# Indirect gathers for the last sequence's input and indirect scatters for the first sequence's output

**Profiler page.** The page is one execution under the profiler, slowest core; times in us unless marked ns, Lnnn a source line. Parts: engine busy times, 40 slices in busy tenths (PEclk is TensorE's granted clock), DMA queues, the critical chain, the costliest instruction groups (busy, mean ns, idle before and its releaser), DMA issues.

```text
span 469.2 us, 10398 instructions
## 1 busy us (share of the span) xinstructions
PE 439.5 (94%) x3624; PEld 299.3 (64%) x3624; DVE 396.6 (85%) x1064; ACT 343.0 (73%) x655; POOL 344.1 (73%) x409
## 2 busy tenths in 40 slices
PE   4997999999899999978999998999999999999996
PEld 4754668788466666545646765576658665766664
DVE  2999899686898888899899989999989867478665
ACT  1698886755989787865798478967995776668552
POOL 2754478999665798689868996799979774477552
PEclk9998999999999999999999999999999999999999
DMA  7300101000310000000000000000000000000000
GB/s 231 116 2 28 41 0 36 2 2 6 116 54 2 2 1 1 1 2 1 1 2 1 0 2 2 1 1 1 1 18 9 1 1 22 2 1 2 24 2 22
DMA packets 7635, 8.98 MB, mean 19 GB/s; under 512 B 800, under 2 KB 5408, under 8 KB 7584
## 3 DMA queue, kind: packets, MB, share of 16 engines
q1 hardware_dynamic: 5328, 7.24, 5.0%
q10 hardware_dynamic: 2256, 1.08, 0.8%
HBM read 7.27 MB, written 1.05 MB: 18 GB/s over the span
## 4 chain that ended last, share of the span: by engine, by line
PE 68%; DVE 11%; issue 7%; ACT 6%; POOL 3%; DMA 2%; SPq 1%; DVEq 0%; POOLq 0%; ACTq 0%
PE bank L1678 11%; PE bank L1679 11%; PE bank L1682 11%; PE bank L1705 6%; PE bank L1707 6%; PE bank L1706 6%; PE bank L1835 3%; DVE x L2139 2%; DMA moe_raw<-in_moe 2%; PE bank L1221 2%; DVE b_hid L2113 2%; PE bank L1712 1%; PE bank L1253 1%; PE bank L1755 1%; ACT b_silu L1893 1%
## 5 line engine op out<-in xcount | busy, mean ns | idle before, releaser
L2411 POOL TENSOR_TENSOR b_hid_lo<-b_hid,b_hid_hi 128x512 f16<-128x512 f32 x143 | 171.3, 1210 | 47.4 <-ACT b_hid_hi L1900 45.4
L1893 ACT ACTIVATE b_silu<-bank 128x512 f32<-128x512 f32 x144 | 85.8, 597 | 47.4 <-PE bank L1682 46.8
L2113 DVE SCALAR_TENSOR_TENSOR b_hid<-bank,b_silu 128x512 f32<-128x512 f32 x144 | 97.4, 685 | 27.2 <-ACT b_silu L1893 18.2
L1678 PE MATMUL bank<-x_hi,wsplit 128*128 128x512 f16 x284 | 107.7, 379 | 3.2 <-DVE b_hid L2113 2.9
L1682 PE MATMUL bank<-x_lo,wsplit 128*128 128x512 f16 x284 | 107.6, 379 | 0.0
L1679 PE MATMUL bank<-x_hi,wsplit 128*128 128x512 f16 x284 | 107.6, 379 | 0.0
L1705 PE MATMUL bank<-wsplit,b_hid_hi 128*128 128x128 f16 x576 | 100.1, 219 | 4.7 <-DVE x L2139 4.5
L1900 ACT CAST b_hid_hi<-b_hid 128x512 f16<-128x512 f32 x144 | 88.1, 612 | 19.3 <-DVE b_hid L2113 18.3
L1707 PE MATMUL bank<-wsplit,b_hid_lo 128*128 128x128 f16 x576 | 100.1, 219 | 0.0
L1706 PE MATMUL bank<-wsplit,b_hid_hi 128*128 128x128 f16 x576 | 100.1, 219 | 0.0
L2139 DVE SCALAR_TENSOR_TENSOR x<-bank,b_w_branch,x 128x128 f32<-128x128 f32 x256 | 71.5, 340 | 8.0 <-PE bank L1707 7.7
(11 more groups left out here) (278 smaller groups left out, 880.7 us busy)
## 6 DMA issues: line engine op xcount, KB each, us to landing
moe_raw<-in_moe SPq DMA_DIRECT2D x9, 384.0 KB, 3.3
x<-in_x ACTq DMA_DIRECT2D x4, 256.0 KB, 9.7
normT<-in_xT SPq DMA_DIRECT2D x4, 256.0 KB, 6.4
out<-x SPq DMA_DIRECT2D x3, 256.0 KB, 2.3
wzx<-in_wzx SPq DMA_DIRECT2D x1, 386.0 KB, 8.7
b_w_rkvo<-in_w_rkvo SPq DMA_DIRECT2D x1, 256.0 KB, 3.0
b_w_fk<-in_w_fk SPq DMA_DIRECT2D x1, 256.0 KB, 2.9
b_w_fv<-in_w_fv SPq DMA_DIRECT2D x1, 256.0 KB, 4.0
```

What stands on the lines that cost most here:

```text
L1678: nc.tensor.matmul(dst, hi, x_hi[:, q % 2, :], start=True, stop=False)
L1893: nc.scalar.activation(silu[:, 2 * (u % 2) + blk, :], gate_ps[blk][:, :], ACT.Silu, scale=GU_UNSCALE).then_inc(silu_ready, 1)
L2113: nc.vector.scalar_tensor_tensor(hid[:, 2 * (u % 2) + blk, :], up_ps[blk][:, :], GU_UNSCALE * H_SCALE, silu[:, 2 * (u % 2) + blk, :], ALU. ...
L2411: nc.gpsimd.tensor_tensor(hid_lo[:, slot, :], hid[:, 2 * (u % 2) + blk, :], hid_hi[:, slot, :], ALU.subtract).then_inc(lo_ready, 1)
```

**Starting point.**

- median time of 2 runs: 470.24 us (468.99 to 471.49)
- span of the profiled execution: 469.2 us
- TensorE (PE) busy: 439.5 us, 94%
- VectorE (DVE) busy: 396.6 us, 85%
- GpSimd (POOL) busy: 344.1 us, 73%
- ScalarE (ACT) busy: 343.0 us, 73%
- load of one sequence of `x`, ACT's queue, 256 KB: 9.7 us median from issue to landing, x4
- store of one sequence of `out`, SyncE's queue, 256 KB: 2.3 us median from issue to landing, x3

**Computes.**

```python
h = rmsnorm(apply_rope(layernorm(x) @ Wq.T) + x)   # x: (4, 512, 128) float32
...
out = x + mixture_of_experts(layernorm(x))          # out: (4, 512, 128) float32
```

**Modification.** ACT no longer loads the last sequence. POOL, once it has filled its constants, makes a table of row numbers with an iota and gathers the last sequence's four tiles, 128 rows each, by that table. At unit 49, place 0, POOL scatters the first sequence's four finished tiles to `out` by the same table, and SyncE no longer stores that sequence. DVE waits for the gathers where it reads the last sequence, and the kernel's end waits for the scatters.

```diff
--- before.py
+++ after.py
@@ -41,6 +41,7 @@
 ACT = mybir.ActivationFunctionType
 F32 = mybir.dt.float32
 F16 = mybir.dt.float16
+U32 = mybir.dt.uint32
 BF16 = mybir.dt.bfloat16
 AX_X = mybir.AxisListType.X
 
@@ -94,12 +95,14 @@
     core.ones = sb("ones", [P, P])
     core.mhalf = sb("mhalf", [P, TILES])
     core.router_w = sb("router_w", [P, EXPERTS])
+    core.token_no = sb("token_no", [P, TILES], U32)
     core.router_s = sb("router_s", [P, 2, EXPERTS], F16)
 
     core.wsplit = sb("wsplit", [P, BRANCHES, 6, FFN], F16)
     core.moe_w_in = [ctx.enter_context(nc.semaphore(f"moe_w_in{e}")) for e in range(BRANCHES)]
     core.cols_in = ctx.enter_context(nc.semaphore("cols_in"))
     core.consts_ready = ctx.enter_context(nc.semaphore("consts_ready"))
+    core.rows_moved = ctx.enter_context(nc.semaphore("rows_moved"))
     core.gate_made = ctx.enter_context(nc.semaphore("gate_made"))
     core.up_made = ctx.enter_context(nc.semaphore("up_made"))
 
@@ -212,7 +215,7 @@
 
         x_in = [sem(f"x_in{s}") for s in range(SEQS)]
         xT_in = [sem("xT_in0")] + x_in[1:]
-        x_landed = [16] + [32] * (SEQS - 1)
+        x_landed = [16] + [32] * (SEQS - 2) + [16]
         wq_made, wq_ready = sem("wq_made"), sem("wq_c")
         wq_in, wzx_in, rope_in = sem("wq_in"), sem("wzx_in"), sem("rope_in")
         veps_ready, xn_turned = sem("veps"), sem("xn_turned")
@@ -397,7 +400,16 @@
                 link(nc.gpsimd.tensor_tensor(ln.nbias[:, tiles], ln.mv[:, tiles, 0], ln.rstd[:, tiles], ALU.mult))
                 link(nc.gpsimd.tensor_scalar(ln.nbias[:, tiles], ln.nbias[:, tiles], -1.0, 0.0, ALU.mult, ALU.add))
 
+            def gather_x(s):
+                link(nc.gpsimd.iota(core.token_no[:], pattern=[[P, TILES]], base=0, channel_multiplier=1))
+                rows = io["x"].rearrange("s t d -> (s t) d")
+                for i in range(TPS * s, TPS * (s + 1)):
+                    nc.gpsimd.indirect_dma_start(
+                        out=x[:, i, :], out_offset=None, in_=rows,
+                        in_offset=bass.IndirectOffsetOnAxis(ap=core.token_no[:, i:i + 1], axis=0)).then_inc(core.rows_moved, 16)
+
             fill_constants()
+            gather_x(SEQS - 1)
             add_q(0)
             add_q(1)
             rsqrt_var(0)
@@ -518,6 +530,8 @@
 
             def statistics(s):
                 dve.wait_ge(x_in[s], x_landed[s])
+                if s == SEQS - 1:
+                    dve.wait_ge(core.rows_moved, 16 * TPS)
                 for i in range(TPS * s, TPS * (s + 1)):
                     last = nc.vector.bn_stats(stats[:, i, :], x[:, i, :])
                 link(last)
@@ -838,7 +854,7 @@
             def load_x():
                 xr = io["x"].rearrange("s (c p) d -> s p c d", p=P)
                 act.dma_start(rope[:], io["rope"]).then_inc(rope_in, 16)
-                for s in range(SEQS):
+                for s in range(SEQS - 1):
                     act.dma_start(x[:, TPS * s:TPS * (s + 1), :], xr[s]).then_inc(x_in[s], 16)
 
             def copy_hT(s):
@@ -2476,8 +2492,18 @@
                 pool.wait_ge(cT_ready, s + 1)
                 nc.gpsimd.tensor_tensor(dif[:], hcT[:, 1:SEQ + 1], hcT[:, 0:SEQ], ALU.subtract).then_inc(dif_ready, 1)
 
+            def scatter_out(s):
+                pool.wait_ge(added, (SEQS + s + 1) * BRANCHES)
+                rows = io["out"].rearrange("s t d -> (s t) d")
+                for i in range(TPS * s, TPS * (s + 1)):
+                    nc.gpsimd.indirect_dma_start(
+                        out=rows, out_offset=bass.IndirectOffsetOnAxis(ap=core.token_no[:, i:i + 1], axis=0),
+                        in_=x[:, i, :], in_offset=None).then_inc(core.rows_moved, 16)
+
             def beside(u, place):
                 here = u, place
+                if here == (49, 0):
+                    scatter_out(0)
                 for q in range(7):
                     if here == ((4, 2), (16, 0), (25, 0), (35, 0), (43, 0), (51, 1), (61, 1))[q]:
                         low_x(q + 1)
@@ -2549,13 +2575,14 @@
                 sp.wait_ge(split_lo, e - MOE_RING - FRONT_SPLITS + 1)
                 sp.dma_start(core.moe_raw[:, e % MOE_RING], io["moe"][e]).then_inc(core.moe_w_in[e], 16)
             dst = io["out"].rearrange("s (c p) d -> s p c d", p=P)
-            for s in range(SEQS - 1):
+            for s in range(1, SEQS - 1):
                 sp.wait_ge(added, (SEQS + s + 1) * BRANCHES)
                 sp.dma_start(dst[s], x[:, of_seq(s), :]).then_inc(stored, 16)
             for c in range(TPS):
                 sp.wait_ge(added, UNITS + c)
                 sp.dma_start(dst[SEQS - 1][:, c, :], x[:, TPS * (SEQS - 1) + c, :]).then_inc(stored, 16)
-            sp.wait_ge(stored, 16 * (SEQS - 1 + TPS))
+            sp.wait_ge(stored, 16 * (SEQS - 2 + TPS))
+            sp.wait_ge(core.rows_moved, 32 * TPS)
 
 
 class Shared:
```

**After the run.** The kernel now needs 0.83% more time.

The changed kernel takes 473.47 us (median of 2 runs, 473.35 to 473.58) against 470.24 us. The ratio is 1.0083, 95% interval 1.0058 to 1.0108: slower by some 0.8%, within 2%. The profiled execution has a span of 471.8 us.

A forecast was written before the change was run, and what follows sets the result against it. The prediction took TensorE to bound the kernel almost everywhere (busy 439.5 of 469.2 us). It added 3.3 us lost at unit 49 and 0.7 us for normalisation and statistics to 470.24, giving 474.2 us, range 470.5 to 480.5.

The forecast's parts named there:

- The head would be free: At the head, iota and four gathers take some 5.5 us within POOL's 8.05 us idle gap; no wait expected.
- An indirect transfer would hold POOL 1.2 us: On POOL, each indirect transfer was estimated at 1.2 us, so the four scatters push POOL back 4.8 us.
- TensorE would lose 3.3 us in front of the down product of unit 49: At unit 49, POOL's 4.8 us delay less 1.03 us of waiting and 0.5 us of slack costs TensorE 3.3 us.
- The normalisation and the statistics behind POOL's additions would add 0.7 us: Behind POOL's additions, ACT's normalisation and the statistics may add 0.7 us.
- TensorE would get nothing back: After unit 49, TensorE is saturated, so it recovers none of the 3.3 us lost.
- The sum: Whole kernel: 470.24 us plus 3.3 us lost by TensorE plus 0.7 us for normalisation and statistics gives 474.2 us.
- The way to over 2%: At 2.8 us per transfer, scatters hold POOL 11.2 us, TensorE loses 9.7: about 483 us; chance slower by over 2% 0.15.

The follow-up runs named there:

- five additions: Kernel before, with POOL held at unit 49, place 0, by four 128x512 additions and one 128x320, no indirect transfers: 474.23 us, ratio 1.0091.
- The four additions of 128x512: Kernel before, with four float32 additions into an unread tile on POOL at unit 49, place 0, no indirect transfers: 472.06 us, ratio 1.0058.

**Why the prediction came out as it did.**

The main cause is that the four scatters hold POOL 5.11 us on end in front of work that TensorE is about to need, at a place where no engine between them has that much slack; from there to its end the kernel lost 4.25 us. With the scatters alone the kernel took 474.10 us; with the gathers alone 469.62; with POOL held about as long (5.2 us) by plain additions and no indirect transfer at all, 474.23; and with the same scatters issued one in each of four later units, 469.54, against 469.43 to 469.84 us for the kernel before beside them. So the transfers' traffic and their being indirect cost nothing that was measured; the time that POOL's queue is blocked at unit 49 does. A single scatter at unit 49, or all four on end at a later unit, was not tried.

Point by point:

- **The head would be free, with 5.5 us of POOL's work in a gap of 8.05 us.** Right. Iota and gathers took 5.41 us (2.92 to 8.33), 2.13 us of the gap stayed, and no statistics waited. With the gathers alone the ratio was 0.9998 (0.9981 to 1.0015).
- **An indirect transfer would hold POOL 1.2 us, 4.8 us for four.** Slightly low: 5.11 us for the scatters, 0.94 to 1.22 us of work for each of the eight transfers and 0.3 us between two.
- **TensorE would lose 3.3 us in front of the down product of unit 49, whose low half is late: 4.8 us of delay, less 1.03 us of POOL's waiting and 0.5 us of slack.** Right as a floor, below which the loss cannot be, and incomplete as a path. With POOL held 5.2 us by additions, and the clock up at this place, that down product began straight behind its low half, 3.61 us later than before, and the kernel lost 3.56 us; with POOL held 4.4 us the two were 2.81 and 2.74 us. The same sum with these holds gives 3.7 and 2.9 us. What it left out are two roads that delay TensorE earlier. POOL's addition for the third sequence stood behind the scatters, DVE waited 3.38 us for it in front of the statistics, and TensorE waited 2.07 us for the hidden product behind those in DVE's own order, which had to read its bank first. The low half of unit 48 ended at 368.91 us, with its down product at 369.27; with the statistics one place later on DVE it came out as a wait of 2.24 us, and the kernel still took 473.31 us. Both take part of the 3.6 us sooner and, while the clock stays up, add nothing to it.
- **The normalisation and the statistics behind POOL's additions would add 0.7 us.** This term was given no working, and nothing like it was measured: the statistics' road lies inside the floor.
- **TensorE would get nothing back.** Right: at the down product of unit 49 the changed kernel was 4.35 us late, and at the end 4.25 us.
- **Nothing was said of the clock.** That was the missing term. After its wait TensorE ran at a granted clock of 0.50 for 3.4 us, 1.7 us of delay. It reached the down product of unit 49 at 375.28 us, 0.9 us after that unit's low half had ended (374.38), and these 0.9 us are what the fall cost above the floor.
- **The sum, 470.24 + 3.3 + 0.7 = 474.2 us.** Measured 473.47, a rise of 3.2 us where 4.0 were forecast. The rise understates the loss, as one of the two executions of the kernel before was 2.5 us slower than the other; in the stretch from unit 49 to the end, 4.25 us were lost. The 0.7 us for the statistics stood by luck where a hold of 5.1 and not 4.8 us and the fall of the clock, 0.9 us, belonged. The number was near the truth with one term that was not there and one missing.
- **The way to over 2%, 2.8 us for one transfer.** It did not come: 1.26 to 1.42 us from one scatter to the next.

The Trainium skill, in "DMA: Bandwidth & Descriptors", section "SWDGE vs HWDGE vs iDMA", says that transfers issued from GpSimd, direct and indirect, have their descriptors computed by software on its Q7 core. The trace fits that, and does not show what POOL does meanwhile: POOL is busy 0.94 to 1.22 us for each of the eight. In "Perfetto Trace Analysis", section "DMA Instruction — SWDGE (GPSIMD)", the Trainium skill says that the profiled end of such an instruction is the end of making descriptors and not of moving data. Here too: the scatters' rows last about 1 us, and their data landed a median of 2.2 us after issue.

**What to carry to other kernels.**

An indirect transfer that POOL issues is work in POOL's queue: price it by its row (about 1.3 us for each 128 rows of 512 bytes here) and put it where that engine waits for another at least as long, not in front of operations that others wait for. Follow every operation behind the inserted work to its reader, through the reader's own order as well. When several roads end within a few tenths of a us, to shorten one of them gains nothing, while to move the block itself gained all here. Their waits are not to be added to the lateness at the last road: that lateness is the loss, and the waits ahead of it are parts of it. What comes on top is what slows the engine itself, here a fall of its clock.

**What the runs showed of the hardware.**

The granted clock of TensorE is not the same from one execution to the next of one kernel. Of 35 executions of the kernel before that ran beside these experiments, 18 had a mean clock of 0.998 or more and a median of 469.03 us, and 17 a lower one and a median of 470.75 us. In the profiled execution of the kernel before the clock fell to 0.50 at 44 us, just after two microseconds in which TensorE was busy 0.39 us; after the change TensorE was busy 0.44 us of the same two and the clock stayed at 1.00. With the statistics one place later it was busy 0.62 us of them and the clock fell within them (mean 0.83); with the scatters alone and with five additions, 0.28 us, and it stayed. The wait of 2.07 us at unit 49 was followed by a fall in the changed kernel, as were those of 2.20 us with the scatters alone and 2.24 us with the statistics later, and one of 2.17 us with five additions was not. Each of the three falls there lasted 3.4 us. What decides stays open. The four additions of 128x512 took 1.10 us each where POOL's other additions of that size took 1.27; why wasn't tried.
